# Attention over user histories: scales before weights, logs copied out of PSUM by two engines, a later projection, and eleven mask expansions on VectorE

## The diff under test

Five things. Ahead of the steps TensorE spreads the scales and counts before it combines the weights (which now go through the bank of the masked sums), and VectorE counts the masks before it copies the weights. The seven turns of logs are copied out of PSUM by VectorE (even turns) and ScalarE (odd turns), and TensorE issues four of them ahead of step 0. The projection of a tile stands at the end of TensorE's step at place 3, and VectorE's closing work on the tile moves one step back (there is one more empty step at the end). The gate values are fetched one tile less far ahead, and two fetches move from steps 0 and 1 to 1 and 2. For groups 4, 8, ..., 44 VectorE expands the mask in one instruction and GpSimd leaves it out. The core of the diff:

```diff
-GATE_BATCHES = [(0, 4, 2), (4, 8, 18), (8, 12, 34), (12, 16, 50)]
+GATE_BATCHES = [(0, 4, 3), (4, 8, 19), (8, 12, 35), (12, 16, 51)]
+def by_vector(group):
+    return group % 4 == 0 and 4 <= group < 48
+def vector_masks(end):
+    return sum(by_vector(group) for group in range(end))
@@ GpSimd
-                if i.inside(0, 4 - FIRST_TILES):
-                    fetch_gate_values(i + FIRST_TILES)
-                if i.const % GROUPS_PER_TILE == 2 and i.per(GROUPS_PER_TILE).inside(0, TILES - 4):
-                    fetch_gate_values(i.per(GROUPS_PER_TILE) + 4)
+                if i.inside(1, 5 - FIRST_TILES):
+                    fetch_gate_values(i - 1 + FIRST_TILES)
+                if i.const % GROUPS_PER_TILE == 2 and i.inside(4, GROUPS) and (i.per(GROUPS_PER_TILE) + 3).inside(0, TILES):
+                    fetch_gate_values(i.per(GROUPS_PER_TILE) + 3)
...
-                if (i + 2).inside(0, GROUPS):
+                if (i + 2).inside(0, GROUPS) and not by_vector(i.const + 2):
                     build_mask_weights(i + 2)
@@ ScalarE
+            def copy_turned_logs(n):
+                first, end = TURNS[n]
+                act.wait_ge(logs_turned, n + 1)
+                nc.scalar.activation(
+                    logs_p[:, :, first:end].rearrange("p m j -> p j m"),
+                    attn_ps[n % 2][:, 0:P * (end - first)].rearrange("p (j m) -> p j m", m=ALL_CHUNKS), ACT.Copy)\
+                    .then_inc(logs_copied_a, 1)
...
             copy_query(Step(0))
-            run_steps(step, 0, GROUPS + 4)
+            copy_turned_logs(1)
+            sum_products(Step(0), 0, 0, 4)
+            copy_turned_logs(3)
+            sum_products(Step(0), 0, 4, SP_[0])
+            copy_sums(Step(1))
+            copy_mean(Step(1))
+            copy_query(Step(1))
+            copy_turned_logs(5)
+            run_steps(step, 1, GROUPS + 5)
@@ TensorE
                 pe.wait_ge(consts_built, 17)
-                pe.wait_ge(weights_loaded, 16 * 3)
-                pe.matmul(max_ps[:, 0:D], wq_sb, wk_sb, start=True, stop=True).then_inc(weights_ps, 1)
-                pe.transpose(turn_ps[:, 0:D], wv_sb, ident[:, :]).then_inc(weights_ps, 1)
-                pe.wait_ge(weights_ready, 2)
                 pe.wait_ge(scale_chain, 4)
                 pe.matmul(scales_ps, spread_scale, group_of, start=True, stop=True).then_inc(scales_spread, 1)
                 pe.matmul(cnt_ps, spread_cnt, tile_of, start=True, stop=True).then_inc(scales_spread, 1)
+                pe.wait_ge(weights_loaded, 16 * 3)
+                pe.matmul(sums_ps[:, 0:D], wq_sb, wk_sb, start=True, stop=True).then_inc(weights_ps, 1)
+                pe.transpose(turn_ps[:, 0:D], wv_sb, ident[:, :]).then_inc(weights_ps, 1)
...
-                if i.const % GROUPS_PER_TILE == 3 and (i - 7).inside(0, GROUPS):
-                    project_values((i - 7).per(GROUPS_PER_TILE))
                 if attend:
                     attention_sums(g, 0, 8)
...
                     turn_attended(i - 3)
+                if i.const % GROUPS_PER_TILE == 3 and (i - 7).inside(0, GROUPS):
+                    project_values((i - 7).per(GROUPS_PER_TILE))
@@ VectorE
+            def expand_marks(g):
+                dve.wait_ge(sums_ready, g.times(1, -1))
+                values, _, bound = row_marks(g)
+                size = CHUNKS * J
+                nc.vector.scalar_tensor_tensor(
+                    out=mask_w[g.const % 2][:, :, :, :].rearrange("p c j b -> p (c j) b"),
+                    in0=values.rearrange("p c (j b) -> p (c j) b", b=1).to_broadcast([P, size, USERS_PER_CHUNK]),
+                    scalar=bound, in1=own_ps.rearrange("p (j b) -> p j b", j=1).to_broadcast([P, size, USERS_PER_CHUNK]),
+                    op0=ALU.is_gt, op1=ALU.mult).then_inc(vector_mask_ready, 1)
...
-                finish, kf = place == 3 and (i - 7).inside(0, GROUPS), (i - 7).per(GROUPS_PER_TILE)
-                closing, kc = place == 0 and (i - 8).inside(0, GROUPS), (i - 8).per(GROUPS_PER_TILE)
+                finish, kf = place == 0 and (i - 8).inside(0, GROUPS), (i - 8).per(GROUPS_PER_TILE)
+                closing, kc = place == 1 and (i - 9).inside(0, GROUPS), (i - 9).per(GROUPS_PER_TILE)
...
                 if (i + 2).inside(2, GROUPS):
-                    mark_rows(i + 2)
+                    if by_vector(i.const + 2):
+                        expand_marks(i + 2)
+                    else:
+                        mark_rows(i + 2)
...
             mark_first()
-            copy_weights()
             count_masks()
             spread_scales()
             place_scales()
             place_users()
+            copy_weights()
             mark_logs()
-            run_steps(step, 0, GROUPS + 4)
+            run_steps(step, 0, GROUPS + 5)
```

More of the change, by code:

```diff
@@ L210, in build @@
         inv_den = vector_ps[:, 150:151]
-        least = vector_ps[:, 151:152]
+        least, half = vector_ps[:, 151:152], vector_ps[:, 152:153]
         logs_v = vector_ps[:, 160:160 + 2 * CHUNKS * J].rearrange("p (c j) -> p c j", j=J)
@@ L279, in build @@
         logs_turned = sem("logs_turned")
-        logs_copied_p = sem("logs_copied_p")
+        logs_copied_v = sem("logs_copied_v")
+        logs_copied_a = sem("logs_copied_a")
         marks_ready = sem("marks_ready")
+        vector_mask_ready = sem("vector_mask_ready")
         users_ready = sem("users_ready")
@@ L370, in build_mask_weights @@
             def build_mask_weights(g):
-                pool.wait_ge(marks_ready, g.times(1, 1))
+                pool.wait_ge(marks_ready, g.times(1, 1) - vector_masks(g.const))
                 if g.due(1, -1):
@@ L539, in step @@
                     sum_products(i - 1, 1, 3, 10)
-                if place == 0 and (i - 8).inside(0, GROUPS):
-                    inverse_deviation(Step(k - 2))
                 if place == 3 and (i - 7).inside(0, GROUPS):
@@ L560, in step @@
                 if place == 0 and (i - 8).inside(0, GROUPS):
+                    inverse_deviation(Step(k - 2))
+                if place == 1 and (i - 9).inside(0, GROUPS):
                     store(Step(k - 2))
@@ L607, in masked_sums @@
                 if n == 0:
-                    pe.wait_ge(mask_w_ready, g.times(1, 1))
+                    if by_vector(g.const):
+                        pe.wait_ge(vector_mask_ready, vector_masks(g.const + 1))
+                    else:
+                        pe.wait_ge(mask_w_ready, g.times(1, 1) - vector_masks(g.const + 1))
                     if g.due(1):
                         pe.wait_ge(sums_copied, g.times(1))
+                    else:
+                        pe.wait_ge(weights_ready, 2)
                 pe.wait_ge(x_loaded[g.const % X_SLOTS][n], g.per(X_SLOTS).times(16, 16))
@@ L642, in attention_sums @@
                     if g.const < 2:
-                        pe.wait_ge(logs_copied_p, len(TURNS))
+                        pe.wait_ge(logs_copied_v, -(-len(TURNS) // 2))
+                        pe.wait_ge(logs_copied_a, len(TURNS) // 2)
                     elif g.const % 2 == 0 and g.due(1, -2):
@@ L656, in turn_logs @@
                     pe.wait_ge(logs_summed, 1)
-                if n >= 2:
-                    pe.wait_ge(logs_copied_p, n - 1)
+                if n >= 2 and n % 2 == 0:
+                    pe.wait_ge(logs_copied_v, n // 2)
+                if n >= 2 and n % 2 == 1:
+                    pe.wait_ge(logs_copied_a, n // 2)
                 for j in range(first, end):
@@ L671, in softmax_denominators @@
                     pe.wait_ge(inv_den_ready, k.times(1))
-                if k.due(1) and g.const % GROUPS_PER_TILE == 1:
+                if k.due(1) and g.const % GROUPS_PER_TILE == 2:
                     pe.wait_ge(short_sums, k.times(WINDOW + 1))
@@ L707, in step @@
                 if i.const == 0:
-                    turn_logs(2)
+                    turn_logs(4)
                 if ahead:
@@ L713, in step @@
                 if i.const == 0:
-                    turn_logs(3)
+                    turn_logs(5)
                 if ahead:
@@ L717, in step @@
                 if i.const == 0:
-                    turn_logs(4)
-                    turn_logs(5)
                     turn_logs(6)
@@ L732, in _ @@
             queries(Step(0))
-            turn_logs(0)
-            turn_logs(1)
-            run_steps(step, 0, GROUPS + 4)
+            for n in range(4):
+                turn_logs(n)
+            run_steps(step, 0, GROUPS + 5)
         @block.vector
@@ L765, in _, with row_marks @@
             nc.vector.memset(least, MASKED / 2).then_inc(consts_cast, 1)
+            nc.vector.memset(half, 0.5).then_inc(consts_cast, 1)
             dve.wait_ge(consts_cast, 7)
+            def row_marks(g):
+                if g.const < FIRST_GROUPS:
+                    return mask_first[:, CHUNKS * g.const:CHUNKS * (g.const + 1), :], half, 0.5
+                return logs_p[:, CHUNKS * g.const:CHUNKS * (g.const + 1), :], least, MASKED / 2
             def mark_rows(g):
```

(32 more changed lines are left out.)

## What the kernel has to compute

```python
maskf = hist_mask.astype(dt)
decay = jnp.exp(-alpha * hist_age_hours) * maskf
mean_hist = (hist_items * maskf[..., None]).sum(1) / (maskf.sum(1, keepdims=True) + 1e-06)
q = mean_hist @ Wq.T
k = jnp.einsum('btd,ed->bte', hist_items, Wk)
v = jnp.einsum('btd,ed->bte', hist_items, Wv)
scores = jnp.einsum('bd,btd->bt', q, k) * scale + jnp.log(decay + 1e-12)
attn = jax.nn.softmax(jnp.where(hist_mask, scores, -jnp.inf), axis=-1)
long_term = jnp.einsum('bt,btd->bd', attn, v)
# short_term, mean_pop, mean_rec: means over 5 items just before position cnt = max(hist_mask.sum(1), 1)
g = jax.nn.sigmoid(jnp.stack([mean_pop, mean_rec], -1) @ gate_w.T + gate_b)
user = g * short_term + (1.0 - g) * long_term
# output: layer norm of user, with ln_gamma and ln_beta
```

## Baseline

| | before |
|---|---|
| median of three runs | 648.25 us (647.82 to 648.77) |
| profiled execution | 649.1 us, span 647.2 us |
| DVE busy | 576.6 us (89%) |
| POOL busy | 558.2 us (86%) |
| PE busy | 544.6 us (84%) |
| ACT busy | 525.6 us (81%) |
| DMA, mean rate | 340 GB/s |
| granted TensorE clock, mean | 0.952 |

### Its profile

One profiled execution on the slowest core, in us unless ns is written; L12 is line 12 of the kernel. 1 busy time (PEld: TensorE's weight loads), 2 busy tenths in 40 slices (PEclk: granted clock), 3 DMA queues, 4 the chain that ended last, 5 costly groups with the idle time before them and its releaser, 6 DMA issues.

```text
span 647.2 us, 24956 instructions
## 1 busy us (share of the span) xinstructions
PE 544.6 (84%) x7744; PEld 360.8 (56%) x7744; DVE 576.6 (89%) x4694; ACT 525.6 (81%) x3161; POOL 558.2 (86%) x262
## 2 busy tenths in 40 slices
PE   0658998989889897997989899898988988999875
PEld 0434665646556565664656466564655646666643
DVE  2799898998969899896999979899798999999995
ACT  3166897979879697987979779796989988999993
POOL 5499998998978899898999979899799989999980
PEclk9998798989979899997999989798999999999989
DMA  8999798998979899897999979799799999999500
GB/s 291 412 407 355 307 404 314 392 388 321 398 272 397 308 398 387 300 401 274 403 355 390 399 260 398 269 415 383 302 399 350 397 397 341 393 384 405 201 23 8
DMA packets 42035, 220.08 MB, mean 340 GB/s; under 512 B 5168, under 2 KB 7856, under 8 KB 41776
## 3 DMA queue, kind: packets, MB, share of 16 engines
q1 hardware_dynamic: 36144, 211.80, 83.4%
q0 software_dynamic: 2304, 5.33, 2.2%
q10 hardware_dynamic: 3456, 1.38, 0.8%
HBM read 217.44 MB, written 1.05 MB: 338 GB/s over the span
## 4 chain that ended last, share of the span: by engine, by line
PE 31%; POOL 24%; ACT 23%; DVE 10%; issue 9%; DMA 2%; ACTq 0%; POOLq 0%; DVEq 0%
ACT products L467 18%; POOL products L366 14%; PE attn_ps L598 14%; PE sums_ps L598 5%; DVE unused_v L789 5%; POOL mask_w L376 5%; PE query_ps L634 4%; PE turn_ps L623 4%; POOL pop_win L391 3%; POOL age_win L391 2%; PE turn_ps L686 2%; DMA products<-in_L_rec_Wv_dram 2%; ACT attended L486 1%; DVE attn_w L848 1%; PE max_ps L696 1%
## 5 line engine op out<-in xcount | busy, mean ns | idle before, releaser
L366 POOL TENSOR_TENSOR products<-x,query_sb 128x1408 f32<-128x1408 f32 x128 | 407.7, 3192 | 43.3 <-ACT products L467 43.1
L467 ACT ACTIVATE products<-products 128x128 f32<-128x128 f32 x1408 | 413.5, 298 | 38.8 <-POOL products L366 36.2
L789 DVE CUSTOM_DVE_ANT_0 unused_v<-x,query_ps 128x128 bf16<-128x128 f32 x1792 | 420.1, 280 | 2.4 <-ACT query_sb L516 2.4
L467 ACT ACTIVATION_READ_ACCUMULATOR products<-products 128x1 f32 x1408 | 268.0, 190 | 0.0
L598 PE MATMUL attn_ps<-x,attn_w 128*32 128x256 f32 (+1 forms) x3328 | 239.3, 400 | 13.9 <-DVE attn_w L848 13.9
L598 PE MATMUL sums_ps<-x,mask_w 128*32 128x256 f32 (+1 forms) x3328 | 199.9, 377 | 1.9 <-POOL mask_w L376 1.8
L598 PEld LDWEIGHTS sums_ps<-x,mask_w 128*32 128x32 f32 (+1 forms) x3328 | 136.9, 110 | 48.7 <-issue 3.2
L598 PEld LDWEIGHTS attn_ps<-x,attn_w 128*32 128x32 f32 (+1 forms) x3328 | 103.5, 113 | 84.8 <-DVE attn_w L848 20.1
L789 DVE DVE_READ_ACCUMULATOR2_ANT raw<- 128x1 f32 x1792 | 148.4, 83 | 0.0
L376 POOL TENSOR_TENSOR mask_w<-marks,own 128x800 f32<-128x800 f32 x64 | 99.4, 1553 | 8.3 <-DVE marks L773 4.5
L848 DVE TENSOR_TENSOR attn_w<-exps,vector_ps 128x800 f32<-128x800 f32 x64 | 62.9, 983 | 11.8 <-ACT exps L479 11.7
(11 more groups left out here) (115 smaller groups left out, 366.3 us busy)
## 6 DMA issues: line engine op xcount, KB each, us to landing
x<-in_r_hist_items_dram SPq DMA_DIRECT2D x64, 1664.0 KB, 7.6
x<-in_r_hist_items_dram SPq DMA_DIRECT2D x64, 1536.0 KB, 11.3
x<-in_r_hist_age_hours_dram SPq DMA_DIRECT2D x1, 1600.0 KB, 9.7
out_dram<-result ACTq DMA_DIRECT2D x16, 64.0 KB, 3.9
attn_w<-in_r_hist_mask_dram SPq DMA_DIRECT2D x1, 400.0 KB, 5.1
pop_win<-n_r_hist_popularity_dram,row_idx POOLq DMA_INDIRECT x16, 5.8
age_win<-in_r_hist_age_hours_dram,row_idx POOLq DMA_INDIRECT x16, 5.9
window<-in_r_hist_items_dram,row_idx POOLq DMA_INDIRECT x16, 6.0
```

What stands on the lines that cost most here:

```text
L366: nc.gpsimd.tensor_tensor(products[c][:, :, :], x[g.const % X_SLOTS][:, c, SV[c]:J, :], query_sb[g.const % 2][:, c:c + 1, :].to_broadcast( ...
L467: ins = nc.scalar.activation(products[c][:, j, :], products[c][:, j, :], ACT.Copy, accum_out=raw[g.const % 2][:, c, SV[c] + j:SV[c] + j + 1])
L789: ins = nc.vector.tensor_tensor_reduce(unused_v[:, UNUSED_BLOCK * (block % UNUSED_BLOCKS) + at, :], x[g.const % X_SLOTS][:, c, j, :], quer ...
```

## On the chip

Change in run time: -4.4%.

The kernel after takes 619.47 us (median of four runs, 617.38 to 625.66), the kernel before in the same comparison 648.51 us; the ratio is 0.956, with an interval of 0.949 to 0.964. The profiled execution of after has a span of 615.6 us, 31.6 us less than the 647.2 us of before.

The account below looks back on a forecast made before the run. The prediction took no single engine to bound the kernel, with GpSimd late at places 2 and 3. Its sum was 648 - 15 (eleven tiles) - 6 (start) = 627 us, 80% range 615 to 638.

Parts of the forecast that it names:

- No single engine bounds; GpSimd is late at places 2 and 3: Tiles of 36.4 to 39.1 us: GpSimd busy 34.4 us plus DMA issues, late at places 2 and 3; ScalarE waits there.
- 1.4 us for each of eleven tiles, 15 us in all: Middle tiles: 1.56 us less GpSimd work at place 2, eleven times; gain 1.4 us per tile, mostly from slow ones, 15 us.
- The pause before the projection and the slower clock behind it make the 2.7 us between a slow tile and a fast one: TensorE's 2.39 us pause and granted clock 0.91 against 1.00 likely explain tiles of 39.1 against 36.4 us.
- With the projection at the step's end TensorE goes on with attention sums, so slow tiles become rare: TensorE at place 3: its remaining wait for ScalarE shrinks by 1.56 us, so slow tiles should become rare.
- VectorE would have 34.4 us per tile, and the DMA could go little below 35: Per tile: VectorE about 34.4 us; DMA, at share 0.96 in the 36.4 us tile, little below 35 us.
- The feared case: VectorE becomes the bound, every tile about 1 us later, start waits anyway: 655 us; chance of slower 0.04.
- About 6 us from the start: Before the tiles: count some 7 us earlier, GpSimd's first product about 6 us earlier; 6 us gained.
- The last four tiles gain little: Last four tiles, outside the eleven credited with 1.4 us each: little gain.

Follow-up runs that it names:

- both undone: The kernel after with all mask expansions back on GpSimd and the projection back ahead of the attention sums of place 3: 642.05 us, ratio 0.989.

## Review

### Why the prediction was right, and where its sum was off

The measured 619.47 us lies in the range of 615 to 638 us, and the kernel is faster, as forecast; the point of 627 us was 7.5 us too high.

**The main cause is the mask expansion that left GpSimd in the step where it also fetches the gate values.** With all expansions back on GpSimd and everything else kept, the kernel takes 640.76 us in place of 619.47. In that step GpSimd has two products of 3.2 us, two indirect fetches (2.4 us with their gaps) and, before, a mask of 1.56 us, with no idle time: it is late, ScalarE waits for its second product (22.6 us over tiles 1 to 10 of the kernel before), and TensorE for ScalarE (22.8 us before the projection). Eleven times 1.56 us less there is 17 us; 21.3 us were measured by the medians, 19.5 us between the profiled executions.

- *No single engine bounds; GpSimd is late at places 2 and 3.* Right. When VectorE took as many masks from the step at place 0 instead, where GpSimd stands waiting anyway, the kernel took 635.71 us: the same work removed, and between 60 and 90% of the effect gone (1.8 of 2.9 per cent by the ratios to the kernel before, 16.2 of 21.3 us by the medians, 12.5 of 14.1 us in tiles 1 to 10 of the profiled executions). When VectorE kept the masks and GpSimd did an unused multiplication of 1.37 us in their place, it took 631.48 us: by the same three measures 41, 56 and 75% of the masks' gain is GpSimd's time in that step. Why the remainder was not lost too stays open.

- *1.4 us for each of eleven tiles, 15 us in all.* This is the term that was mis-sized. Tiles 1 to 10 gained 26.4 us in the profiled executions, 2.6 us each. Between two kernels that differ only in the masks, these tiles gain 14.1 us with the projection at the end of the step and 18.7 us with it ahead (371.44 to 357.36, and 376.44 to 357.73), 1.4 to 1.9 us for each mask. About 7.3 us more (383.74 to 376.44) come from the rest: the closing work moved to later steps, the fetches moved, the new start. The sum had put these at nothing. They lie in the last steps of the tiles, which went from 131.1 to 118.4 us while the other thirty steps grew by 5.4 us. Which of them it was, was not tried, and the size is uncertain: the profiled execution with masks and projection both put back was the fastest of its four, 5.4 us below their median.

- *The pause before the projection and the slower clock behind it make the 2.7 us between a slow tile and a fast one.* Half right. The pause was there in both tiles, 2.39 us in the slow one and 2.38 us in the fast one; the whole difference was the clock, behind which 16 attention matmuls took 1.89 us in the one and 1.07 in the other. That a shorter pause saves both is right, and with the projection ahead more came back than the mask's own length: the last step of a tile with the mask on GpSimd took 12.62 us and one without it 9.54 us. TensorE's pause was 2.13 us in the one and 0.60 us in the other. Some way behind the longer pause 16 attention matmuls took 1.94 us in place of 1.07, and the granted clock over the step was 0.86 in place of 1.00, that is, part of it at the lower of the two levels, 1.2 in place of 2.4 GHz. With the projection at the step's end, as in the kernel after, no such surplus is shown: there the ten tiles lost 14.1 us for ten masks of 1.56 us. The Trainium skill, "TensorE: Matmul & The Clock Gate", section "HAM oscillation — how this bites in real kernels", describes a kernel in which TensorE waits in every round and starts every next round at the slow clock. This trace agrees in part: the clock fell behind waits that recur in every tile, but the first 16 matmuls behind the pause of 2.13 us still took 1.07 us, and behind the pause of 2.38 us it did not fall at all.

- *With the projection at the step's end TensorE goes on with attention sums, so slow tiles become rare.* This step failed: slow tiles did become rare, but not through the projection. Of tiles 1 to 10, nine took more than 37 us before and two do in after. With the projection put back ahead and all else kept, the kernel took 617.27 us, not distinguishable from 619.47, and again two of these tiles took more than 37 us; with the masks on GpSimd, moving it to the end took the median from 642.05 to 640.76 us, within the 10 us by which those runs scatter. The pause does not go away, it moves: ScalarE writes the attended sums and, 0.16 us later, the masked sums (169.38 and 169.54 us in the trace with both undone), and TensorE needs the second a few matmuls after the first. With the masks on GpSimd, TensorE's waits for these two were 33.2 us over tiles 1 to 10 with the projection ahead (16.9 and 16.3) and 29.9 us with it at the end; with the masks on VectorE they were 20.8 and 18.7 us. Only GpSimd's earlier product shortened them.

- *VectorE would have 34.4 us per tile, and the DMA could go little below 35.* The first about held: tile 2 of after has 34.09 us of VectorE's work in 34.25 us, an expansion costs 0.98 us there, and over tiles 1 to 10 VectorE is busy for 352.17 of 357.36 us, 35.2 us per tile. The second was a little too high: that tile has a DMA share of 1.01 at 400 GB/s, where the fastest tile read before the forecast showed 375 GB/s at 0.96. That bound was one reason for taking 1.4 us. The feared case, that VectorE becomes the bound and costs 1 us in every tile, did not come, though the tiles now leave it almost no idle time. The Trainium skill, "SBUF — State Buffer", section "Who interferes with whom", states that a VectorE instruction with at most one input from SBUF, outside the two-port modes, doesn't contend with GpSimd; the expansion reads one input from SBUF and one from PSUM, GpSimd's products that run beside an expansion take 3.19 to 3.21 us, and all of its products 3196 ns in the mean in after and 3192 before, so the trace agrees.

- *About 6 us from the start.* Right, a little low: tile 1 begins 7.5 us earlier (70.13 to 62.67). The count comes 7.3 us earlier and GpSimd's first product 4.9 us (about 6 were forecast); the other 2.6 us come in tile 0. In the kernels with masks or projection undone tile 1 begins between 62.3 and 63.8 us, so this gain doesn't depend on them. The start alone was not undone.

- *The last four tiles gain little.* They lost 2.6 us: with the shorter fetch distance the last fetch falls into tile 12, where GpSimd still expands the mask, and that tile went from 34.12 to 37.10 us.

### What to carry to other kernels

When all engines are about equally busy, look for the step in which one of them has extra work and no idle time, and take work away there: the same instruction taken out of another step brought between a tenth and two fifths as much. A pause of TensorE in each round is worth more than its length where the granted clock dips behind it, so price it from several rounds with and without: here the same pause did not always bring the dip. Moving the instruction that waits helps only if what comes next doesn't wait for the same engine.

### What the hardware showed that I had not expected

Behind a pause of about 2 us in every tile TensorE's granted clock mostly fell to its lower level for some of the matmuls (16 of them in 1.94 us in place of 1.07): in tiles 1 to 11 of the kernel before behind nine pauses of 1.96 to 2.40 us, and not behind two of 2.38 and 2.39 us. With both edits undone it fell only after the first 16 matmuls behind a pause of 2.13 us. The mask expansion, a product over 800 columns with two broadcast inputs, takes 1552 ns on GpSimd; on VectorE it takes 980 ns with the comparison included, and another product of 800 columns 986 ns, so the comparison costs nothing there. The DMA queues of one core reached 400 GB/s over a whole tile.
